# Expert weight copy moved from ScalarE to VectorE, and result rows stored two blocks at a time

**Profile.** One profiled execution on the slowest core, in us unless ns is written; L12 is line 12 of the kernel. 1 busy time (PEld: TensorE's weight loads), 2 busy tenths in 40 slices (PEclk: granted clock), 3 DMA queues, 4 the chain that ended last, 5 costly groups with the idle time before them and its releaser, 6 DMA issues. The chain is left out here.

```text
span 1269.1 us, 36731 instructions
## 1 busy us (share of the span) xinstructions
PE 1187.4 (94%) x8352; PEld 807.7 (64%) x8353; DVE 798.9 (63%) x2511; ACT 781.2 (62%) x1900; POOL 636.2 (50%) x658
## 2 busy tenths in 40 slices
PE   6999799699999999999999998899999999999989
PEld 3554466588888888888888887634444444444447
DVE  7776698444444444444444443499989899899933
ACT  3555356477777777777777766536666666666653
POOL 1434130475555555555555554366666666666620
PEclk9999899899999999999999999979999999999989
DMA  6655210387777777777777899435556555555513
GB/s 217 164 160 147 66 27 1 93 251 220 215 211 211 221 215 215 212 206 213 219 213 215 237 184 172 125 94 157 161 135 161 159 140 151 152 153 137 134 55 121
DMA packets 141209, 207.57 MB, mean 164 GB/s; under 512 B 23777, under 2 KB 113889, under 8 KB 141154
## 3 DMA queue, kind: packets, MB, share of 16 engines
q1 hardware_dynamic: 112674, 120.11, 31.7%
q0 software_dynamic: 27648, 86.02, 26.9%
q10 hardware_dynamic: 832, 0.79, 0.3%
HBM read 243.26 MB, written 63.97 MB: 242 GB/s over the span
## 5 line engine op out<-in xcount | busy, mean ns | idle before, releaser
L988 POOL DMA_INDIRECT xb<-token_rows,idx_ring_x x320 | 303.3, 948 | 252.6 <-DVE ys L1115 205.6
L1019 PE MATMUL psum<-xTe,wgu 128*128 128x128 f32 x2560 | 370.2, 288 | 0.5 <-ACT wgu L1071 0.2
L1019 PEld LDWEIGHTS psum<-xTe,wgu 128*128 128x128 f32 x2560 | 312.5, 192 | 57.0 <-ACT wgu L1071 50.5
L1605 POOL DMA_INDIRECT yg<-expert_rows,idx_ring x256 | 259.8, 1015 | 131.8 <-issue 60.2
L1435 ACT ACTIVATE pT<-psum 128x384 f32<-128x384 f32 (+1 forms) x512 | 218.1, 466 | 148.9 <-PE psum L1313 137.3
L1500 DVE CUSTOM_DVE_ANT_0 masked<-psum,mask_q 128x384 f32<-128x384 f32 (+1 forms) x512 | 249.5, 519 | 27.4 <-PE psum L1320 21.8
L1115 DVE TENSOR_SCALAR ys<-psum,xb 128x256 f32<-128x256 f32 x320 | 154.8, 484 | 159.7 <-PE psum L1029 127.2
L1106 DVE TENSOR_TENSOR aT<-gate,psum 128x128 f32<-128x128 f32 x320 | 92.0, 288 | 181.6 <-PE psum L1019 179.4
L1071 ACT COPY wgu<-wb 128x512 f32 x320 | 197.9, 619 | 11.3 <-PEq L629 4.4
L1029 PE MATMUL psum<-wb,aT 128*128 x640 | 194.9, 386 | 9.2 <-DVE aT L1106 4.6
L1328 PE MATMUL psum<-qk 98*128 98x384 bf16 (+1 forms) x512 | 162.4, 319 | 15.0 <-DMA qk<-nmaxT 12.9
(11 more groups left out here) (136 smaller groups left out, 1129.8 us busy)
## 6 DMA issues: line engine op xcount, KB each, us to landing
wb<-in_w_exp SPq DMA_DIRECT2D x320, 384.0 KB
expert_rows<-ys SPq DMA_DIRECT2D x320, 128.0 KB
qk<-q_parts SPq DMA_DIRECT2D x64, 128.0 KB
qk<-k_parts SPq DMA_DIRECT2D x64, 128.0 KB
q_parts<-wb SPq DMA_DIRECT2D x32, 192.0 KB, 2.8
k_parts<-wb SPq DMA_DIRECT2D x28, 192.0 KB, 2.8
token_rows<-rows SPq DMA_DIRECT2D x8, 640.0 KB, 3.9
xb<-token_rows,idx_ring_x POOLq DMA_INDIRECT x320, 3.6
```

What stands on the lines that cost most here:

```text
L988: nc.gpsimd.indirect_dma_start(out=xb[:, r, :], out_offset=None, in_=rows_d, in_offset=bass.IndirectOffsetOnAxis(ap=idx_ring[:, q, r:r + 1 ...
L1019: last = nc.tensor.matmul(banks[bank + r % 2][:, 0:P], wgu[:, r % NW, h, part * I:(part + 1) * I], xT[:, r % 2, h, :], start=(h == 0), sto ...
L1605: nc.gpsimd.indirect_dma_start(out=yg[:, h, k, :], out_offset=None, in_=y_d, in_offset=bass.IndirectOffsetOnAxis(ap=idx_ring[:, h, k:k + 1 ...
```

**Starting point.**

- time, median of 3 runs (lowest to highest): 1271.58 us (1269.6 to 1271.73)
- the profiled execution's own time, its span: 1271.06 us, 1269.1 us
- busy over the span: PE, PEld, DVE, ACT, POOL: 94%, 64%, 63%, 62%, 50%
- 300 to 700 us, expert loop: granted clock, DMA share: 1.00, 0.72 to 0.74
- the same stretch: blocks (copies of weights), us for one: 225, 1.78
- the same stretch: ACT, DVE, POOL busy in 100 us: about 70.5, 43.2, 54
- 700 to 780 us: DMA share: 0.91
- DVE product (L1106), mean of one: 288 ns

**Computes.**

```python
xn = layernorm(x)
affinity = sigmoid(xn @ router_w); top_scores, top_idx = top_k(affinity, 8)   # weights normalised to sum 1
gate_out = xn @ expert_gate_k[e]          # 256 -> 128
up_out   = xn @ expert_up_k[e]            # 256 -> 128
expert_act = silu(gate_out) * up_out
routed = sum over e of (expert_act * weight[e]) @ expert_down_k[e]            # 128 -> 256
out = x + attention(xn) + shared(xn) + routed
```

**Patch.** The copy of gate and up columns (`copy_w`) is issued by VectorE, after the scale of each block, and no longer by ScalarE; it copies the same 128 x 512 float32 elements three blocks ahead, and waits for the same semaphores. VectorE now also reads the places of the weights from the packed table. `ys` has four buffers of two blocks in place of four of one; SyncE stores each pair in one transfer after the second of them is ready, and VectorE waits for a free buffer only at the first of a pair.

```diff
-    ys = sb("ys", [P, YR, D])
+    ys = sb("ys", [P, YR, 2, D])
...
-                sp.dma_start(y_d[bass.ds(i * (XR * P) + r * P, P), :], ys[:, r % YR, :]).then_inc(y_out[r % YR], 16)
+                sp.dma_start(y_d[bass.ds(i * (XR * P) + (r - 1) * P, 2 * P), :].rearrange("(n p) c -> p n c", p=P),
+                             ys[:, r // 2 % YR, :, :]).then_inc(y_out[r // 2 % YR], 16)
...
-                    store(i, r)
+                    if r % 2 == 1:
+                        store(i, r)
...
         @block.scalar
-            def copy_w(i, r, at):
...
-                nc.scalar.copy(wgu[:, r % NW, :, :].rearrange("p h c -> p (h c)"), wb[:, bass.ds(at, 4 * I)]
-                        ).then_inc(wgu_ready, 1)
...
                     if exists(i, r + 2):
                         silu(i, r + 2)
-                    if exists(i, r + 3):
-                        copy_w(i, r + 3, at[r + 3])
...
         @block.vector
+            def copy_w(i, r, at):
...
+                dve.wait_ge(w_in[r % WR], i * (16 * XR // WR) + 16 * (r // WR + 1))
+                if not first(i) or r >= NW:
+                    dve.wait_ge(u_ready, i * XR + (r - NW + 1))
+                nc.vector.tensor_copy(wgu[:, r % NW, :, :].rearrange("p h c -> p (h c)"), wb[:, bass.ds(at, 4 * I)]
+                               ).then_inc(wgu_ready, 1)
...
-                if not first(i) or r >= YR:
-                    dve.wait_ge(y_out[r % YR], i * (16 * XR // YR) + 16 * (r // YR))
+                if r % 2 == 0 and (not first(i) or r >= 2 * YR):
+                    dve.wait_ge(y_out[r // 2 % YR], i * (16 * XR // (2 * YR)) + 16 * (r // (2 * YR)))
...
-                nc.vector.tensor_scalar(ys[:, r % YR, :], banks[Y + r % 2][:, 0:D],
+                nc.vector.tensor_scalar(ys[:, r // 2 % YR, r % 2, :], banks[Y + r % 2][:, 0:D],
...
             def step(i):
+                places = fields(dve, packed[:, AT_F, :], XR // PACK + 1, i * (XR // PACK), WORD)
+                at = [unpack(places, k, WR - 1) * WCOLS for k in range(XR + 3)]
                 for r in range(XR):
                     if exists(i, r + 1):
                         product(i, r + 1)
                     take_y(i, r, e[r])
+                    if exists(i, r + 3):
+                        copy_w(i, r + 3, at[r + 3])
```

More of the change, by code:

```diff
@@ L1063, in silu @@
                 nc.scalar.activation(gate[:, r % 2, :], banks[G + r % 2][:, 0:P], ACT.Silu).then_inc(gate_ready, 1)
-            def copy_w(i, r, at):
-                act.wait_ge(w_in[r % WR], i * (16 * XR // WR) + 16 * (r // WR + 1))
-                if not first(i) or r >= NW:
-                    act.wait_ge(u_ready, i * XR + (r - NW + 1))
-                nc.scalar.copy(wgu[:, r % NW, :, :].rearrange("p h c -> p (h c)"), wb[:, bass.ds(at, 4 * I)]
-                        ).then_inc(wgu_ready, 1)
             def step(i):
-                words = fields(act, packed[:, AT_F, :], XR // PACK + 1, i * (XR // PACK), WORD)
-                at = [unpack(words, k, WR - 1) * WCOLS for k in range(XR + 3)]
                 for r in range(XR):
@@ L1091, in _ @@
             silu(0, 0)
-            copy_w(0, 2, at[2])
             copy_x(0, 2)
@@ L1124, in step @@
                     take_y(i, r, e[r])
+                    if exists(i, r + 3):
+                        copy_w(i, r + 3, at[r + 3])
+            places = fields(dve, packed[:, AT_F, :], 1, 0, WORD)
+            at = [unpack(places, k, WR - 1) * WCOLS for k in range(3)]
+            copy_w(0, 0, at[0])
+            copy_w(0, 1, at[1])
+            copy_w(0, 2, at[2])
             product(0, 0)
@@ L1611, in _ @@
             for r in range(YR):
-                pool.wait_ge(y_out[r], 16 * (NB_ROUTED // YR))
+                pool.wait_ge(y_out[r], 16 * (NB_ROUTED // (2 * YR)))
                 pool.sem_inc(pool_tick, 1)
```

**Effect.** Run time went down by 3.1%.

The changed kernel takes 1230.16 us (median of 8 runs, 1228.02 to 1233.13) against 1270.28 us for the kernel before in the same rounds (1266.99 to 1272.73): a ratio of 0.9686, 95% interval 0.967 to 0.9702, or 40.1 us less. The profiled execution after has a span of 1225.6 us.

What follows compares the result with a forecast made beforehand. With the copy out of the TensorE-ScalarE loop, TensorE itself was taken to bound a block, at 1.66 us. Sum: 1271.6 - 38 (blocks) + 7 (DMA-bound end) - 5 (stores) = 1236 us, 1214 to 1256 in 8 of 10 cases.

Steps and rivals of the forecast that it cites:

- a loop of 1.78 us: Middle of the expert stage: TensorE and ScalarE close each block's period; the change takes the 0.62 us copy out.
- VectorE would have room: VectorE per block: 0.29 us product, 0.48 scale, at most 0.69 copy; 1.46 us in all, below what TensorE needs.
- due more than one period later: VectorE's weight copy, following a block's scale, is due more than one period later, so should be off the path.
- only 0.12 of the 0.20 us of idle weight load would come back: TensorE per block: turns' matmuls run 0.38 us over the 0.20 us gap, so 0.12 is gained; period 1.66 us.
- each block of the main part would gain alike: Expert stage: 0.12 us gained per block, 320 x 0.12 = 38 us, before 7 us off for the end.
- some 55 blocks at the end would gain little: Towards the expert stage's end, DMA is busy at 0.91; some 55 blocks give little, taking 7 us off the gain.
- larger store buffers would give back 5 us: Of the scale's 32.3 us of waits for stores, eight blocks of buffer may give back 5 us.
- The way to a slower kernel: VectorE's SBUF copies stretch GpSimd's gathers by 0.6 us each: period 1.85 us, about 1293 us; slower by over 0.2%: 0.09.

**Why the prediction was right, and where its steps were off.**

The prediction was 1236 us (1214 to 1256); 1230.16 us were measured. The main cause of the 40 us is the one it named: in the kernel before, ScalarE issued the weight copy behind silu, silu waited for TensorE's gate half, and TensorE's next weight load waited for the copy, a loop of 1.78 us. What shows it: with ScalarE's order alone changed, copy first and silu last, and nothing moved to VectorE, the kernel took 1204.82 us (before: 1267.17) with blocks of 1.545 us. With the copy on VectorE and the stores of before it took 1230.6 us, 36.6 us less than before and within the noise all of the change's gain; with the new stores alone 1267.79 us, no gain. VectorE was not needed for the gain; being out from behind silu was.

That the sum came within 6 us is in part luck. The 255 blocks ahead of the last 64 gave 39.7 us, where 0.12 us for each would have made 31, and the stores gave none of the 5 us set down for them. Point by point:

- That VectorE would have room (0.29 us of product, 0.48 of scale, at most 0.69 of copy) held: the copy took 0.51 us, and a plain block lasts 1.55 us.
- That the copy on VectorE, behind the scale, would be due more than one period later did not hold. It is used 0.79 us after it starts, half a period, and is ready 0.27 us ahead of the weight load (medians between 300 and 690 us); with the copy on ScalarE and ahead of silu it was ready 1.00 us ahead. In a plain block 0.27 us was enough, so the gain came. Where the copy was late by more, TensorE stood still: 5.92 us when a memset on GpSimd held the copy, and 5.20 us when the scale in front of it had waited 6.14 us for a store.
- That only 0.12 of the 0.20 us of idle weight load would come back, because the turns' matmuls run over it for 0.38 us, was mis-sized. A plain block lost 0.23 us (1.78 to 1.55). The step took a row's length for the time that the matmul occupies TensorE. In the changed kernel gate and up begin 0.22 us after the two turns begin (0.35 before), though the turns' row is 0.38 us long; and from their start to the next down it is 0.89 us where it was 1.00, since their first weight load now runs under the turns. The Trainium skill (TensorE: Matmul & The Clock Gate, section Back-to-back issue gap) says that in a stream of loads and matmuls the spacing of matmuls is set by both, pipelined; the trace agrees in kind: about 0.11 us from one 128-column matmul to the next, 275 ns for one by its own row.
- That each block of the main part would gain alike left out the head of a step. VectorE now loads two tables there in place of one, its first product came 1.4 us late, and a step of 16 lasts 26.13 us where 16 plain blocks make 24.7; with the copy on ScalarE and ahead of silu it lasted 24.87. This gave back some 1.3 us of each step, which makes up most of the 25 us between the changed kernel and that one. Moving the loads behind the product mostly moved TensorE's wait to the copy: 1224.36 us. Whether the loads' own time is the whole cause is not settled. So the gain was 0.151 us a block (2.42 us / 16), near the 0.12 of the prediction for a reason other than the one it gave.
- That some 55 blocks at the end would gain little came true as a number: from block 255 on, 120.3 us became 119.2. The reason given, DMA, is only part of it. DMA was busy at 0.89 and more from 700 to 760 us (0.34 to 0.40 in the 20 us behind that); yet between 730 and 740 us, at 0.89, TensorE did 80 matmuls, as many as in the middle of the stage. Much of the loss lies in the two halts of 5.92 and 5.20 us. The first is a new one, from the memset, and cost about 5 us: with the memset cut in eight the last 64 blocks took 113.9 us and the kernel 1224.2 us. What the second one, behind the wait for a store, cost in the end was not tested.
- That larger store buffers would give back 5 us was wrong: alone they cut the scale's waits for stores from 32.3 to 7.2 us and the time not at all (ratio 1.0006, 0.9993 to 1.0019). The last 64 blocks did take 3.9 us less in its trace, but the steps in the middle took 0.13 us more each. In the fastest kernel, with ScalarE's order alone changed, the scale waited 51.9 us for stores.
- The way to a slower kernel, copies holding up GpSimd's gathers, didn't happen: a gather took 948 ns before and 958 after, and TensorE waited 6.8 us for gathered rows before and 6.7 after. (The 0.30 us between two gathers that it reckoned with is their shortest idle time; the mean is 252.6 us / 320, 0.79 us.) A hold-up came the other way round and once, from the memset.

**What to carry to other kernels.**

On an engine that works in order, look at what stands in front of an operation whose data is long there: if that is an operation that waits for the engine which needs the result, it closes a loop, and a change of order can be worth more than a change of engine. Before moving work to another engine, count what moves with it, such as the register loads at the head of a loop step, and what shares something with it. A wait for a buffer that is 32 us long in a list of waits is not 32 us of time; try the buffer alone. Where an operation is moved, look also at how long before its use it is ready there: 0.27 us was enough for a plain block, and not when something in front of it was late.

**What the runs showed of the hardware.**

A VectorE copy between two SBUF tiles and a GpSimd memset shut each other out: the copy took 6.98 us under a memset of 6.92 us, where its median is 0.456 us. Two more of these kernels with the copy on VectorE and the memset whole show the same, 6.97 and 6.88 us. With eight memsets (8.32 us in all) no copy took over 1.01 us, so the hold is by instruction. There it also shows from the other side: the four memsets that began while a copy ran took 1.23 us, the other four 0.95. One of each kind, from the timeline with the memset in pieces:

```profile
749.05 1.01 DVE L1092 COPY wgu<-wb 128x512 f32 x1
749.73 1.23 POOL L1003 MEMSET qk<- 2x1024 bf16 x1
...
755.31 0.95 POOL L1003 MEMSET qk<- 2x1024 bf16 x1
```

VectorE's scale and product, which read PSUM, were not held: under the same memset in the kernel before they took their usual time, as its timeline shows.

```profile
795.00 6.92 POOL L998 MEMSET qk<- 2x8192 bf16 x1
...
795.82 0.48 DVE L1115 TENSOR_SCALAR ys<-psum,xb 128x256 f32<-128x256 f32 x1 [0.37 <-DMA expert_rows<-ys]
...
797.14 0.29 DVE L1106 TENSOR_TENSOR aT<-gate,psum 128x128 f32<-128x128 f32 x1 [0.84 <-PE psum L1019]
```

The Trainium skill (SBUF — State Buffer, section Who interferes with whom) says that copies in VectorE's two-port modes and GpSimd share a pair of ports, which the first to issue holds for its whole instruction while the other is fully blocked, and that VectorE operations with at most one SBUF input outside those modes don't contend. Both agree with these rows; which mode the copy ran in, no row says.

The halt of 5.92 us was followed by a slow stretch: TensorE's granted clock was 0.52 between 755 and 760 us, close to the lower of its two levels (1.2 of 2.4 GHz), and the eight matmuls of gate and up behind the halt took 2.08 us where eight take 1.06.
